# A graph attention layer on one core: one-hot table work spread over all steps, 26 table groups, other engine orders, fewer VectorE operations

## The diff under test

The table groups become 26 and the gathered groups, and so the steps, 75. Builds, table multiplies and picks of scores become units in one queue, which a planner lays into the four quarters of every step by assumed costs (0.62, 0.457 and 2.1). The first table group is started ahead of the loop. Builds use three PSUM tiles (the tile of the picks is the third), four `keyed` buffers and sixteen `low_hot` buffers; the low marks of a group are made by two operations of 1024 elements. On VectorE the maximum is taken negated with its floor in one reduction, the slots' nodes come from a table made once, the block's masking and maximum become one operation; the drops of the block and the final ReLU move to ScalarE, which also copies the block's sums out of PSUM. The rings of groups and edge features grow to 12 and 4, and the last target of every tile comes from the host's layout.

```diff
--- before.py
+++ after.py
-RING = 10
+RING = 12
+ATTR_RING = 4
+KEYED = 4
+LEAD = 2
+DENSE_SHARE = 0.26
+FIRST_WORK = 1
+PICK_AFTER = (4, 12)
+COUNT_PARTS = 4
...
-        nd = (self.groups - 3) // 4
-        self.dense = [4 * d + 6 for d in range(nd)]
-        assert not self.dense or self.dense[-1] < self.groups - 1
+        nd = int(self.groups * DENSE_SHARE)
+        self.steps = self.groups - nd
+        self.slope = P * n_nodes / n_edges
+        self.spread_work(nd)
+        self.dense = [min(self.kept_at[d] + 1, self.steps - 1) + d for d in range(nd)]
         self.gathered = [g for g in range(self.groups) if g not in self.dense]
-        self.steps = len(self.gathered)
-        self.slope = P * n_nodes / n_edges
-        self.order = []
+        assert len(self.gathered) == self.steps
+        self.order = [self.dense[0]] if nd else []
         for k, g in enumerate(self.gathered):
             self.order.append(g)
-            if k % 3 == 2 and k // 3 < nd:
-                self.order.append(self.dense[k // 3])
+            if k in self.scored_in:
+                self.order.append(self.dense[self.scored_in[k]])
...
+    def spread_work(self, nd):
+        queue = []
+        for d in range(nd):
+            queue += [("build", d, i) for i in range(TILES)]
+            at = 0
+            for end, h in ((PICK_AFTER[0], 0), (PICK_AFTER[1], 1), (self.blocks, None)):
+                queue += [("table", d, j) for j in range(at, min(end, self.blocks))]
+                at = min(end, self.blocks)
+                if h is not None and d + 1 < nd:
+                    queue.append(("pick", d + 1, h))
+        cost = {"build": 0.62, "table": 0.457, "pick": 2.1}
+        quarters = 4 * (self.steps - FIRST_WORK - 3)
+        share = sum(cost[u[0]] for u in queue) / quarters
+        self.work = [[] for _ in range(4 * self.steps)]
+        self.build_end, self.pick_at, self.scored_at, self.kept_at = {}, {}, {0: -1}, {}
+        left, at = 0.0, 0
+        for s in range(4 * FIRST_WORK, 4 * self.steps):
+            left = min(left + share, 2 * share)
+            while at < len(queue):
+                kind, d, i = queue[at]
+                if kind == "build" and s < 4 * (self.scored_at.get(d, self.steps) + 1):
+                    break
+                if kind != "build" and self.build_end[d if kind == "table" else d - 1] >= s:
+                    break
+                if kind == "pick" and i == 1 and self.pick_at[(d, 0)] + 2 > s:
+                    break
+                if left < cost[kind] / 2:
+                    break
+                self.work[s].append(queue[at])
+                left -= cost[kind]
+                at += 1
+                if kind == "build" and i == TILES - 1:
+                    self.build_end[d] = s
+                if kind == "pick":
+                    self.pick_at[(d, i)] = s
+                    if i == 1:
+                        self.scored_at[d] = -(-s // 4)
+                if kind == "table" and i == self.blocks - 1:
+                    self.kept_at[d] = s // 4
...
+        t_built.append(t_picked)
...
-                def slot_nodes(g):
-                    q, n = plan.turn[g], plan.count(g)
-                    t, r = g * TILES, plan.rows(g)
-                    nc.vector.tensor_tensor(node_row[:, 0:r].rearrange("p (t j) -> p t j", j=PITCH),
-                                            reach_iota.unsqueeze(1).to_broadcast([P, n, PITCH]),
-                                            base_bc[:, t:t + n].unsqueeze(2).to_broadcast([P, n, PITCH]), ALU.add
-                                            ).then_inc(node_row_ready, 1)
-                    dve.wait_ge(node_row_ready, q + 1)
...
+                def mark_low(d, h):
+                    here = slice(h * HALF, (h + 1) * HALF)
+                    dve.wait_ge(low_ready, d + 1)
+                    if d:
+                        dve.wait_ge(build_done, TILES * d)
+                    nc.vector.tensor_tensor(low_hot[:, here, :], low_iota.unsqueeze(1).to_broadcast([P, HALF, P]),
+                                            split[:, 0, here].unsqueeze(2).to_broadcast([P, HALF, P]), ALU.is_equal
+                                            ).then_inc(low_hot_ready, 1)
...
                 def prepare(d, tiles):
                     for i in tiles:
-                        n, s = TILES * d + i, (TILES * d + i) % 3
-                        if i == 0:
-                            dve.wait_ge(dense_exp_ready, d + 1)
-                            nc.vector.tensor_copy(dense_w, dense_exp[:]).then_inc(dense_w_ready, 1)
-                            dve.wait_ge(dense_w_ready, d + 1)
-                        if n >= 3:
-                            dve.wait_ge(build_done, n - 2)
-                        nc.vector.tensor_scalar(low_hot[:, s, :], low_iota, split[:, 0, i:i + 1], None, ALU.is_equal)
+                        n, s = TILES * d + i, (TILES * d + i) % KEYED
+                        if n >= KEYED:
+                            dve.wait_ge(build_done, n - KEYED + 1)
                         w = dense_w[:, i * PITCH:i * PITCH + REACH].unsqueeze(2).to_broadcast([P, REACH, BLOCKS])
                         nc.vector.tensor_tensor(keyed[:, s, :, :],
                                                 high_pick[:, i, :].unsqueeze(1).to_broadcast([P, REACH, BLOCKS]), w,
                                                 ALU.mult).then_inc(prepared, 1)
...
                 def block_choice(b):
                     here, first = plan.of_block[b], pair_count[b]
-                    dve.wait_ge(slot_node_ready, max(plan.turn[g] for g in here) + 1)
                     if b:
                         dve.wait_ge(choice_ready, first)
-                    nc.vector.tensor_scalar(block_ids[:], slot_node[:], float(b * P), None, ALU.subtract).then_inc(ids_ready, 1)
-                    dve.wait_ge(block_spread, b + 1)
-                    if b:
-                        dve.wait_ge(block_summed, b)
-                    for i, g in enumerate(here):
-                        n = plan.rows(g)
-                        nc.vector.tensor_scalar(choose[0:n, i, :], t_blockmax[0:n, :], slot_max[0:n, g % RING:g % RING + 1],
-                                                0.0, ALU.subtract, ALU.max).then_inc(drop_ready, 1)
+                    nc.vector.tensor_scalar(block_ids[:, 0:len(here)], slot_node[:, here[0]:here[-1] + 1], float(b * P), None,
+                                            ALU.subtract).then_inc(ids_ready, 1)
...
+                gathered_masked(0)
+                for k in range(ALL):
                     g = plan.gathered[k] if k < STEPS else None
+                    b, d = block_in(k), scored_in(k)
+                    first = 4 * k
+                    follow(first - 1)
+                    prepare(*ahead(first))
                     if g is not None:
                         maximum(g)
                     if b is not None:
+                        block_choice(b)
                     if g is not None:
                         shift_down(g)
+                    prepare(*ahead(first + 1))
+                    follow(first)
+                    if d is not None:
+                        dense_masked(d)
+                    if g is not None:
+                        for of, h in plan.dots[k][0:1]:
                             dots(of, h)
                     if b is not None:
                         block_total(b)
+                    if d is not None:
+                        maximum(plan.dense[d])
+                    prepare(*ahead(first + 2))
+                    follow(first + 1)
                     if g is not None:
+                        for of, h in plan.dots[k][1:]:
+                            dots(of, h)
+                    if b is not None:
+                        block_bias(b)
+                    if d is not None:
+                        shift_down(plan.dense[d])
+                    prepare(*ahead(first + 3))
+                    follow(first + 2)
+                    if d is not None:
+                        mark_low(d, 0)
+                        mark_low(d, 1)
+                        weigh(d)
+                    if b is not None:
+                        block_out(b)
+                    if block_in(k + 1) is not None:
+                        block_maximum(block_in(k + 1))
+                    if k + 1 < STEPS:
+                        gathered_masked(k + 1)
...
+                def build(d, i):
+                    n = TILES * d + i
+                    if i == 0:
+                        pe.wait_ge(low_hot_ready, 2 * d + 2)
+                        pe.wait_ge(product_ready, 2 * d + 2)
+                    pe.wait_ge(prepared, n + 1)
+                    if n >= 3:
+                        pe.wait_ge(build_kept, n - 2)
+                    pe.matmul(t_built[n % 3][:, 0:REACH * BLOCKS], low_hot[:, i, :],
+                              keyed[:, n % KEYED, :, :].rearrange("p s b -> p (s b)"), start=True, stop=True
```

(125 more changed lines are left out.)

439 lines of the change are left out of this document (193 added, 246 removed).

## The computation

```python
def _L0_gnn_ref(x, edge_index, edge_attr, Wn, bn, We, be, attn):
    src, dst = edge_index[0], edge_index[1]        # 206250 edges, sorted by dst
    h = x @ Wn.T + bn                              # 6250 nodes, 256 wide
    e = edge_attr @ We.T + be                      # 128 -> 256
    a = leaky_relu(sum((h[src] + e) * attn, -1), 0.01)
    m = segment_max(a, dst, num_segments=6250)
    a = exp(a - m[dst])
    a = a / (segment_sum(a, dst, num_segments=6250)[dst] + 1e-16)
    return relu(segment_sum(h[src] * a[..., None], dst, num_segments=6250))
h = maximum(layernorm(x), 0.0)
out = x + _L0_gnn_ref(h, stack([src, dst]), edge_attr_128, Wn, bn, We, be, attn)
```

## Baseline

| | |
|---|---|
| timed, median of 3 | 1804.49 us (1789.88 to 1807.34) |
| the profiled execution's own time | 1796.32 us |
| its span | 1794.5 us |
| TensorE matmul busy | 1338.3 us (75%), 7455 instructions |
| TensorE weight loads busy | 947.3 us (53%) |
| VectorE busy | 1269.8 us (71%), 6461 instructions |
| ScalarE busy | 522.9 us (29%), 1185 instructions |
| GpSimd busy | 1180.7 us (66%), 1246 instructions |
| mean granted TensorE clock | 0.918 of full speed |

### One profiled run, no edit

How to read it: one execution, slowest core, us unless ns; L and a number is a source line. 1 busy time by engine, 2 the same in 40 slices (tenths; PEclk the granted TensorE clock), 3 DMA queues, 4 the chain that set the end, 5 groups by cost and what they waited for, 6 DMA issues and landing times.

```text
span 1794.5 us, 26862 instructions
## 1 busy us (share of the span) xinstructions
PE 1338.3 (75%) x7455; PEld 947.3 (53%) x7455; DVE 1269.8 (71%) x6461; ACT 522.9 (29%) x1185; POOL 1180.7 (66%) x1246
## 2 busy tenths in 40 slices
PE   0135887887887877877877987887887887787775
PEld 0023654664654654654655764654665565574553
DVE  7466777777667677687686678677777777768744
ACT  4112233233233232242242332333233233233211
POOL 0477766767667657667667766767767767766771
PEclk9957999998889999999999989999999999999996
DMA  7666766666566656656656756766666666666651
GB/s 234 210 177 179 196 182 174 192 182 194 165 175 179 185 166 178 191 162 177 202 151 179 213 162 176 210 183 181 193 186 190 181 185 190 183 191 173 179 159 32
DMA packets 318179, 322.93 MB, mean 180 GB/s; under 512 B 40232, under 2 KB 272464, under 8 KB 318032
## 3 DMA queue, kind: packets, MB, share of 16 engines
q0 software_dynamic: 58944, 162.29, 32.6%
q1 hardware_dynamic: 259088, 158.93, 30.4%
HBM read 308.27 MB, written 12.85 MB: 179 GB/s over the span
## 4 chain that ended last, share of the span: by engine, by line
PE 36%; DVE 24%; POOL 18%; issue 13%; DMA 3%; ACT 2%; DVEq 0%; POOLq 0%
POOL rows L651 18%; PE t_built L1009 12%; PE t_dense_sum L1021 11%; DVE attr L663 6%; DVE keyed L783 4%; PE t_rows_sum L986 3%; DMA rows<-row_table,src_idx 3%; PE t_picked L998 3%; PE t_block L1044 2%; DVE low_hot L781 2%; DVE block_masked L803 2%; DVE block_max L807 2%; DVE choose L833 2%; DVE block_masked L794 1%; PE t_block L1059 1%
## 5 line engine op out<-in xcount | busy, mean ns | idle before, releaser
L651 POOL DMA_INDIRECT rows<-row_table,src_idx x1228 | 1176.6, 958 | 575.9 <-issue 356.3
L1021 PE MATMUL t_dense_sum<-t_rows,built 128*128 128x257 f32 x2352 | 555.1, 387 | 0.6 <-issue 0.6
L1021 PEld LDWEIGHTS t_dense_sum<-t_rows,built 128*128 128x128 f32 x2352 | 442.2, 194 | 68.7 <-issue 7.4
L663 DVE CUSTOM_DVE_ANT_0 attr<-attr,beside 128x128 f32<-128x128 f32 x1612 | 341.4, 283 | 13.4 <-DMA attr<-in_edge_attr 13.3
L1009 PE MATMUL t_built<-keyed,low_hot 128*128 128x343 f32 x768 | 333.0, 575 | 13.2 <-ACT built L1182 6.2
L1182 ACT COPY built<-t_built 128x343 f32<-128x343 f32 x384 | 168.8, 445 | 264.3 <-PE t_built L1009 256.6
L1009 PEld LDWEIGHTS t_built<-keyed,low_hot 128*128 128x128 f32 x768 | 161.3, 236 | 155.3 <-DVE keyed L783 75.2
L783 DVE TENSOR_TENSOR keyed<-high_pick,beside 128x343 f32<-128x343 f32 x384 | 193.0, 503 | 0.0
L1148 ACT ACTIVATE weights<-masked 128x128 f32<-128x128 f32 (+1 forms) x77 | 23.8, 309 | 497.3 <-DVE masked L721 497.2
L781 DVE TENSOR_SCALAR low_hot<-beside,split 128x128 f32<-128x128 f32 x384 | 133.3, 347 | 41.0 <-PE t_built L1009 38.0
L986 PE MATMUL t_rows_sum<-rows,weights 128*32 128x257 f32 x2456 | 155.8, 395 | 1.5 <-ACT weights L1148 1.5
(11 more groups left out here) (111 smaller groups left out, 1279.6 us busy)
## 6 DMA issues: line engine op xcount, KB each, us to landing
attr<-in_edge_attr SPq DMA_DIRECT2D x201, 512.0 KB, 5.8
src_wide<-in_src_rows SPq DMA_DIRECT2D x48, 512.0 KB, 5.6
rows<-row_table,src_idx POOLq DMA_INDIRECT x1228
x_here<-in_x SPq DMA_DIRECT2D x48, 128.0 KB, 5.6
out<-gained SPq DMA_DIRECT2D x48, 128.0 KB
row_table<-t_rows SPq DMA_DIRECT2D x4, 903.0 KB
t_rows<-in_x SPq DMA_DIRECT2D x4, 896.0 KB, 11.5
row_table<-t_rows SPq DMA_DIRECT2D x2, 1032.0 KB
```

What stands on the lines that cost most here:

```text
L651: pool.indirect_dma_start(rows[:, (k % 2) * TILES + i, :], None, table, bass.IndirectOffsetOnAxis(ap=src_idx[:, k % 4, i:i + 1], axis=0)). ...
L663: last = nc.vector.tensor_tensor_reduce(attr[:, s, j, :], attr[:, s, j, :], v_bc, 1.0, 0.0, ALU.mult, ALU.add, attr_dot[:, place, t:t + 1])
L1021: mm = pe.matmul(t_dense[0:SLOTS, :], built[:, j, :], t_rows[:, j, 0:D + 1], start=(j == 0), stop=(j == BLOCKS - 1))
```

## Timing with the edit

The kernel now needs 5.0% less time.

The kernel after takes 1709.05 us (median of four, 1702.84 to 1718.65) against 1802.39 us before: ratio 0.9497, 95% interval 0.9427 to 0.9566. Its profiled execution took 1705.27 us with a span of 1703.4 us.

What follows compares the result with a forecast made beforehand. The prediction took GpSimd's gather as the bound: 1794.5 less 40 us of gather and at most 159 us of waiting gives a 1596 us floor; 60 us of remaining waiting makes 1656, forecast as 1660 us, range 1610 to 1735.

Steps and rivals of the forecast that it cites:

- the one from uneven steps to the layout: GpSimd's 158.8 us wait for multiplies comes from uneven steps; spreading builds and table multiplies evenly can remove at most all of it.
- 40 us "for certain" from two gathered groups less: GpSimd's gather: two groups leave it, so 32 tiles at 1.248 us, 40 us, are removed for certain.
- The sum: Floor of 1596 us for the kernel plus about 60 us of remaining waiting: 1656, set at 1660 us.
- 60 us of waiting on GpSimd: Waiting expected to stay because TensorE's steps need some 20.5 to 21 us against 20 of gather: about 60 us.
- 18.5 us of TensorE work a step at a share of 87%: TensorE's estimated work per step, at its densest step's busy share, gives steps of some 20.5 to 21 us.
- 1.248 us a tile: GpSimd's pace before the change, transfers plus issue gaps per gathered tile, used to price the 32 tiles saved.
- TensorE's busy time, forecast at 1340 to 1410 us: TensorE's total work, from 1338.3 us before, with 74 us added by two more table groups and builds tightening.
- The rival that was feared: In-order engines meet four times a step; late ScalarE copies or VectorE marks cost TensorE 4 us a step, about 1860 us; slower: 0.05.

## Looking back

### Why the prediction was right, and where its reasons were wrong

**The time and the direction held, the size less so.** 1660 us were forecast, 1610 to 1735 us as the range; 1709.05 us were measured. From the 1804.49 us known then, that was a gain of 144 us; 93 us were measured.

**The gain does not come from the layout of the table work nor from the two groups, but from the rest of the change: fewer VectorE operations, the drops on ScalarE, the new order of the blocks' merge and of the engines.** With the units laid as before and 24 table groups, but all these in place, the kernel took 1677.22 us, 121 us less than the kernel before. With the same 24 groups spread evenly it took 1695.47 us: spreading costs 18 us. How much VectorE's operations weigh is shown from two sides. With operations of 200 us put back into the new kernel (low marks tile by tile, slots' nodes, an operation for every drop, a second maximum for every block) it took 1819.87 us against 1709.05 us, and the whole gain was gone. With the slots' nodes left out and the marks made in two operations a group, the kernel before became 35 us faster. The first number is what such work costs in the new order, where it stands elsewhere than it did; the second is the part of the gain that is traced.

**The step that failed is the one from uneven steps to the layout.** The prediction read steps of 15.5, 29.1 and 22.0 us, put GpSimd's 158.8 us of waiting down to sixteen builds bunched into one of them, and expected their spreading to remove most of it. Uneven steps do go with the waits: of the 66 steps that are left in a kernel with 24 table groups without the first and last five, 31 were longer than 24 us before, 12 with all changes and the units spread evenly, 6 with them bunched, and GpSimd waited 158.8, 43.4 and 24.2 us. But bunched builds are not what makes them uneven. What TensorE did in the long step of the kernel before, from 816.9 to 846.0 us, and behind it (start us, us, engine, line, what, count, idle before):

```profile
829.25 0.47 PE L965 MATMUL t_max<-ident,masked 128*128 128x128 f32 x1 [5.53 <-DVE masked L692]
829.51 5.38 PE L1009 MATMUL t_built<-keyed,low_hot 128*128 128x343 f32 x12
836.23 0.49 PE L1031 MATMUL t_block<-block_diag,ones 128*128 128x128 f32 x2 [1.34 <-DVE block_diag L812]
...
836.91 1.53 PE L1009 MATMUL t_built<-keyed,low_hot 128*128 128x343 f32 x4
838.72 2.26 PE L1009 MATMUL t_built<-keyed,low_hot 128*128 128x343 f32 x6 [0.28 <-ACT built L1182]
842.28 1.98 PE L1044 MATMUL t_block<-sums,choose 128*128 128x257 f32 x8 [1.30 <-DVE choose L833]
...
850.08 4.66 PE L1009 MATMUL t_built<-keyed,low_hot 128*128 128x343 f32 x10
```

A build leaves two records, so the long step holds eleven builds and not sixteen. TensorE stood 8.5 us in it, and VectorE ended 8.2 us of that. The 21.25 us of VectorE work in this step are the number that the prediction named and then did not price. That the time still fell into the range was in part luck: what the spreading was to give came from other parts of the change.

**VectorE is not the busiest engine, yet in the new kernel what stands ahead of the masked scores costs about its full time.** VectorE is 64% busy there, TensorE 80%. A step on TensorE opens with the transpose of the masked scores, which VectorE makes last, behind the block's maximum and, where a table group begins, the low marks; TensorE waits 136.6 us for it in all. Putting back only the marks tile by tile and the second maximum, 81 us of work that stands there, took the kernel to 1798.77 us, 90 us more, and that wait to 209.3 us. Putting back the other 119 us, which stand in the middle of a step, cost 43 us and raised that wait by only 16 us. A late multiply then holds GpSimd's row buffers: its wait rose from 92.8 to 189.4 us with the first, to 141.2 us with the second. The Trainium skill, Perfetto Trace Analysis, section "Optimization Strategy", tells the reader to look for the gaps on the engine that matters and for the instruction that ends them; by that rule the trace agrees, with VectorE's masked scores as what ends the largest total of TensorE's waits. The total must be read with what VectorE waited for: in the fastest kernel, with the units bunched, it was 224.2 us, and VectorE itself stood 107.2 us for gathered rows. The same section says that interleaving stretches with different limits may help; here the measurement decides, 1% against it.

**The forecast of 40 us "for certain" from two gathered groups less was not a gain of the kernel.** The gather did become shorter: the span without GpSimd's wait for multiplies was 1649.9 us with 24 table groups and 1610.6 us with 26. But the wait itself was 43.4 us with 24 groups and 92.8 us with 26. The kernel with 24 groups took 1695.47 us, 0.7% less by the ratios, with overlapping intervals. Moving work from GpSimd to a TensorE that is 80% busy bought nothing.

**The sum missed by two terms.** The forecast left 60 us of waiting on GpSimd; 92.8 us stayed. Its own terms come to more than it wrote: 18.5 us of TensorE work a step at a share of 87% are 21.3 us and not 20.5 to 21, which leaves some 95 us over 75 steps. It also kept 1.248 us a tile; 1.264 us were measured, 19 us over 1196 tiles. TensorE's busy time, forecast at 1340 to 1410 us, was 1361.3 us, and the builds went from 0.87 to (212.1 + 113.7) / 416 = 0.78 us.

**The rival that was feared, in-order engines that keep TensorE waiting at every step, came in a smaller form**, and its price was added up wrongly: 4 us on each of 75 steps are 300 us, which leads from 1660 to 1960 us and not to 1860 us. TensorE's wait for the masked scores, 136.6 us over 75 steps, is 1.8 us a step, as it was before with 141.8 us over 77. The merge of the blocks is where waiting went away: TensorE waited 107.0 + 70.5 + 35.3 us for the block's mean, maximum and choices before, and 15.2 us in the merge after. With all the VectorE work put back this stayed at 15.4 us, so the loss of that run lies elsewhere, and what the new merge gave by itself is not shown.

**What stays open.** In the old order, without the slots' nodes and with the low marks in two operations a group, the kernel took 1763.53 us, 35 us less than before; the new kernel in the old layout is 121 us ahead. The 86 us between them are the drops moved to ScalarE, the block's maximum in one operation and made a step ahead, the other orders, the third PSUM tile for builds and the smaller changes; these were not run apart. Nor was it tried why the even layout makes the gather wait more than the bunched one, or why a tile takes 16 ns longer.

### What to carry to other kernels

Before work is spread to even out steps, find the one instruction that the busiest engine waits for at the step's boundary and what its producer does ahead of it in program order: 81 us of work there cost 90 us, 119 us elsewhere on the same engine 43 us. Then look what the producer itself waited for, because a wait that goes back to the gather is slack. Price a move off the pacing engine by the slack of the engine that receives it. Run each part of a large change alone: here the layout and the group count that gave the change its name lost or gave nothing, and of the rest, which carried it, only 35 us of 121 us are traced to single parts.

### What the runs showed of the hardware

A gap on TensorE can cost more than its length. In the kernel after, TensorE stood 2.88 us ahead of a step's transpose and the next 6.1 us ran at a granted clock of 1.00; with 81 us of VectorE work put back the same gap was 5.70 us, the clock behind it 0.55, and four records of the first builds took 2.55 us for 1.40 us. The Trainium skill, TensorE: Matmul & The Clock Gate, Part 1, says that the clock is gated by how busy the engine has been recently; the trace agrees, with 0.55 behind the long gap and 1.00 behind the short one. The kernel after pays this too: behind a gap of 3.35 us ahead of a pick of scores the clock was 0.66 in the next 2.9 us and 0.50 in the 3.1 us behind them. Over the whole kernel, with that work put back, the same 7707 matmuls were busy for 1385.5 us in place of 1361.3 us, at a mean granted clock of 0.909 in place of 0.931.

Sixteen marks of 128 elements took 4.22 us and two of 1024 took 2.35 us for the same 2048 results; the two forms are different instructions, and both read the same numbers from PSUM. The Trainium skill, VectorE: DVE Perf Modes, section on the TRN2 errata, gives the cost of a VectorE instruction with its source in PSUM as a fixed part and a part per element, so that many small operations pay the fixed part many times; the trace agrees: the 14 operations more cost 1.87 us.
